# A gated block with a mixture of experts: shared units behind the last expert, all experts through zeroed sums

**Profile.** How to read it: one execution, slowest core, us unless ns; L and a number is a source line. 1 busy time by engine, 2 the same in 40 slices (tenths; PEclk the granted TensorE clock), 3 DMA queues, 4 the chain that set the end, 5 groups by cost and what they waited for, 6 DMA issues and landing times.

```text
span 362.1 us, 5101 instructions
## 1 busy us (share of the span) xinstructions
PE 309.8 (86%) x1578; PEld 255.4 (71%) x1578; DVE 212.3 (59%) x522; ACT 124.6 (34%) x353; POOL 197.5 (55%) x232
## 2 busy tenths in 40 slices
PE   3898767899999899978939949999999998999860
PEld 1898756789988689857727636677777676776850
DVE  3689984877699896796054211132433443478286
ACT  2438346822772006630456000333122332432000
POOL 2899967384888668827744750022514433684200
PEclk9999969699999999996978988999999999999895
DMA  5989999820111201104981013057769999679796
GB/s 178 292 280 297 268 369 359 225 78 32 65 57 44 67 32 62 57 16 136 276 241 43 2 37 95 0 155 169 171 142 275 277 310 228 104 106 256 192 339 216
DMA packets 52890, 59.27 MB, mean 164 GB/s; under 512 B 6618, under 2 KB 48470, under 8 KB 52864
## 3 DMA queue, kind: packets, MB, share of 16 engines
q1 hardware_dynamic: 42336, 47.24, 43.8%
q0 software_dynamic: 7248, 8.56, 12.3%
q10 hardware_dynamic: 3280, 3.15, 2.6%
HBM read 36.83 MB, written 26.81 MB: 176 GB/s over the span
## 4 chain that ended last, share of the span: by engine, by line
PE 39%; DVE 20%; DMA 15%; issue 15%; another core or an unknown queue 5%; ACT 2%; SPq 2%; POOL 1%; DVEq 0%; ACTq 0%; POOLq 0%
DMA expert_sum<-arena,ide 9%; PE pg L1058 8%; PE pu L1058 7%; DVE arena L777 5%; PE Y L1046 3%; PE Y L1210 3%; PE Y L1048 3%; PE Y L1047 3%; PE pu L1089 3%; DVE arena L769 3%; DMA shared<-expert_sum 2%; PE pg L1089 2%; DMA arena<-in_ctx_dram 2%; DVE arena L766 2%
## 5 line engine op out<-in xcount | busy, mean ns | idle before, releaser
L472 POOL DMA_INDIRECT expert_sum<-arena,ide x29 | 45.0, 1552 | 79.0 <-DVE arena L957 58.6
L395 POOL DMA_INDIRECT dispatched<-rows,dsu x64 | 63.7, 995 | 34.0 <-issue 19.4
L385 POOL TENSOR_TENSOR arena<-arena 128x256 f32<-128x256 f32 x96 | 57.8, 638 | 4.3 <-ACT arena L486 3.9
L1046 PE MATMUL Y<-arena 128*128 128x192 f32 x128 | 33.8, 347 | 9.3 <-DVE arena L769 9.3
L777 DVE TENSOR_REDUCE arena<-arena 128x128 f32<-128x1024 f32 x32 | 38.7, 1211 | 0.2
L943 DVE TENSOR_TENSOR arena<-arena,Y 128x176 f32<-128x176 f32 x32 | 10.8, 338 | 47.1 <-ACT arena L683 45.3
L676 ACT ACTIVATE arena<-Y,wn 128x128 f32<-128x128 f32 x64 | 20.0, 364 | 44.2 <-PE Y L1201 37.6
L549 ACT ACTIVATE silu<-pg 128x512 f32<-128x512 f32 x20 | 11.9, 595 | 61.4 <-PE pg L1058 61.4
L1048 PE MATMUL Y<-arena 128*128 128x192 f32 x128 | 32.7, 339 | 0.0
L1047 PE MATMUL Y<-arena 128*128 128x192 f32 x128 | 32.7, 339 | 0.0
L787 DVE TENSOR_TENSOR act<-silu,pu 128x512 f32<-128x512 f32 x20 | 13.7, 684 | 30.9 <-PE pu L1058 18.3
(11 more groups left out here) (179 smaller groups left out, 641.4 us busy)
## 6 DMA issues: line engine op xcount, KB each, us to landing
dispatched<-zrow SPq DMA_DIRECT2D x1, 4624.0 KB, 21.4
arena<-dispatched SPq DMA_DIRECT2D x32, 144.5 KB
expert_sum<-zrow SPq DMA_DIRECT2D x2, 2176.0 KB, 17.5
shared<-expert_sum SPq DMA_DIRECT2D x8, 512.0 KB, 7.3
arena<-in_L_ffn_w_gate_dram SPq DMA_DIRECT2D x22, 176.0 KB
arena<-in_L_ffn_w_up_dram SPq DMA_DIRECT2D x22, 176.0 KB
arena<-in_L_ffn_w_down_dram SPq DMA_DIRECT2D x22, 176.0 KB
arena<-taps SPq DMA_DIRECT2D x4, 512.0 KB, 5.9
```

What stands on the lines that cost most here:

```text
L385: ins = pool.tensor_tensor(o[:, :, blk], i0, i1, ALU.mult)
L395: pool.indirect_dma_start(buf, bass.IndirectOffsetOnAxis(ap=dsu[:, t % 2, j:j + 1], axis=0), rows[:, t % 2, j // K, :], None, bounds_check ...
L472: pool.indirect_dma_start(accs[a], bass.IndirectOffsetOnAxis(ap=ide[:, e % NO:e % NO + 1], axis=0), ye[:, e % NO, :], None, compute_op=ALU ...
L1046: pe.matmul(yv[:, 0], TT[:, h, P:L], kvv[:, 0], start=True, stop=True)
```

**Old kernel.**

| | us |
|---|---|
| timed, median of 3 (lowest, highest) | 349.8 (349.69, 349.81) |
| span of the profiled execution | 362.1 |
| PE busy in it | 309.8 |
| VectorE busy | 212.3 |
| ScalarE busy | 124.6 |
| POOL busy | 197.5 |

**Reference program.**

```python
x = x + tanh(g_xattn) * xattn(ctx, ctx, layernorm(x), ssm_kernel, D, 8)
inp = layernorm(x)
n = w_norm * (inp * rsqrt(mean(inp * inp) + 1e-6))        # 2048 tokens
probs = softmax(n @ w_router); w_topk, sel = top_k(probs, 4)  # 32 experts
# each expert e takes the first CAP = 128 tokens that chose it
y[e] = (silu(buf[e] @ w_gate[e]) * (buf[e] @ w_up[e])) @ w_down[e]   # F = 176
out = zeros.at[tok].add(y * w_topk)
sh = silu(n @ sw_gate) * (n @ sw_up) @ sw_down            # FS = 704
out = out + sigmoid(n @ w_shared_gate) * sh
x = x + tanh(g_ffn) * (inp + out)
```

**Modification.**

- The units 32 to 39 no longer stand between the experts. They run after expert 31 (`UNITS_END`).
- The one-hot matrices, the halves and `own` are gone. All 32 experts are added in DRAM.
- `x_sb` stays what it is: base plus the down units so far. Nothing is written from it to a sum; all three sums are zeroed at the start.
- `sum_of` gives all three sums for e < 21, then sums 0 and 1. Sum 2 is complete after expert 20.
- Sum 2 is loaded behind the token load of expert 31 and added to `x_sb` under the experts 25 to 31 (`add_sum`, L946 of the changed kernel), then sum 0 and sum 1 are loaded in eight pieces each; their adds stand between the uses of the units. The sums lie where the weights of slots 5 to 15 were. For that, experts 28 to 31 take the slots 0 to 3 again, loaded when experts 16 to 19 are through (`slot_of`).
- Batches 12 and 13 of the down units keep their banks pu and pg, 14 and 15 write to two banks of Y, so none of the four waits for VectorE. These four uses are the last work of VectorE.

```diff
-OPEN, CLOSE, OWN = 15, 24, 3
-ADDED = E - OWN
-OHN = 512
-ONEHOT_AT = 24
+CLOSE, MIX = 21, 25
+SPENT = E - 4
...
-        onehot = sb("onehot", [P, OWN, B * S], F32R)
...
+        sums = [c[0][:, at:at + B * L].rearrange("p (b l) -> p b l", l=L) for at in (B * L, 0, c_slots - B * L)]
...
-        y_split = [swgu[LO].rearrange("p c f -> p (c f)")[:, i * NY:(i + 1) * NY].rearrange("p (e l) -> p e l", l=L) for i in range(2)]
-        sums = [shared[:, 2 * NY + i * B * L:2 * NY + (i + 1) * B * L].rearrange("p (b l) -> p b l", l=L) for i in range(3)]
...
-        def down_out(b):
+        def down_out(gs, b):
+            if gs == G - 1 and b >= 2:
+                return Y[:, b - 2, 0:L]
             return (pu, pg)[b % 2][:, 0:L]
...
-        FINE = (2, 1, 1)
+        FINE = (2, 2, 1)
         fin_sem = [[sem(f"sum{a}_in{i}") for i in range(FINE[a] * G)] for a in range(3)]
 
         def sum_of(e):
-            if e < OPEN:
-                return 1 + e % 2
             return e % 3 if e < CLOSE else e % 2
+
+        def slot_of(e):
+            return e % NW if e < SPENT else e - SPENT
+
+        def fills(e):
+            return sum(slot_of(i) == slot_of(e) for i in range(e + 1))
 
         def adds_before(e):
             return 16 * sum(sum_of(i) == sum_of(e) for i in range(e))
 
         def all_added(a):
-            return 16 * sum(sum_of(e) == a for e in range(ADDED))
+            return 16 * sum(sum_of(e) == a for e in range(E))
...
-            sp.dma_start(accs[0][B * S:, :], zrow[:, 0:L]).then_inc(s["acc_init"], 16)
-            for a in accs[1:]:
+            for a in accs:
                 sp.dma_start(a.rearrange("(n p) l -> p n l", p=P),
                              zrow[:, 0:L].rearrange("p (o r) -> p o r", o=1).broadcast_to([P, ACCR // P, L])).then_inc(s["acc_init"], 16)
             for e in range(NPRE):
...
-            PACE = range(E - NW)
             for e in range(E):
-                if e == len(UNITS_EXPERT):
-                    sp.wait_ge(s["down_used"], GB * G)
-                    for i in range(G):
-                        sp.dma_start(accs[0][i * GB * S:(i + 1) * GB * S, :].rearrange("(b p) l -> p b l", p=P),
-                                     x_sb[:, GB * i:GB * (i + 1), :]).then_inc(s["base_in"], 16)
-                for j in range(E - NW):
-                    if PACE[j] == e:
-                        sp.wait_ge(s["e_y"], e + 1)
-                        weights(j + NW)
+                if e + NW < SPENT:
+                    sp.wait_ge(s["e_y"], e + 1)
+                    weights(e + NW)
+                if NW <= e < NW + E - SPENT:
+                    sp.wait_ge(s["e_y"], e + 1)
+                    weights(e - NW + SPENT)
                 if e + NX < E:
                     sp.wait_ge(s["e_yout"], e + 1)
                     load_xe(e + NX)
...
             load_sum(2)
+            load_sum(0)
             load_sum(1)
-            load_sum(0)
...
-            pool.iota(iota_t, pattern=[[1, OHN]], base=0, channel_multiplier=0, allow_small_or_imprecise_dtypes=True
-                      ).then_inc(s["iota_ready"], 1)
             pool.wait_ge(s["acc_init"], 48)
-            for e in range(ADDED):
+            for e in range(E):
                 a = sum_of(e)
-                if e == OPEN:
-                    pool.wait_ge(s["base_in"], 16 * G)
...
-            def y_high(e):
-                act_e.wait_ge(s["e_yout"], e + 1)
-                act_e.activation(y_split[HI][:, e - ADDED], ye[:, e % NO, :], ACT.Copy).then_inc(s["y_high"], 1)
-
             e_xT(0)
             e_xT(1)
             for e in range(E):
                 e_silu(e)
                 if e + 2 < E:
                     e_xT(e + 2)
-                if 1 <= e <= len(UNITS_EXPERT):
-                    silu(UNITS_EXPERT[e - 1])
-                if e >= ADDED + 2:
-                    y_high(e - 2)
-            y_high(E - 2)
-            y_high(E - 1)
+            for n in UNITS_END:
+                silu(n)
             for i in range(2 * G):
-                act_e.wait_ge(s["fin_add"], i + 1)
+                if i < 2 * (G - 1):
+                    act_e.wait_ge(s["fin_add"], i + 1)
+                else:
+                    act_e.wait_ge(s["down_used"], GB * (G - 1) + 2 * (i - 2 * (G - 1)) + 2)
                 act_e.dma_start(out[2 * i:2 * i + 2].rearrange("b s l -> s b l"), x_sb[:, 2 * i:2 * i + 2, :]).then_inc(s["out_done"], 16)
...
-                if e < ADDED:
-                    dve.tensor_copy(ide[:, e % NO:e % NO + 1], xe[:, e % NX, ROW - 1:ROW])
+                dve.tensor_copy(ide[:, e % NO:e % NO + 1], xe[:, e % NX, ROW - 1:ROW])
                 dve.tensor_scalar(ye[:, e % NO, :], y_out(e), xe[:, e % NX, L + e:L + e + 1], None, ALU.mult
                                   ).then_inc(s["e_yout"], 1)
 
-            def onehot_part(i, k):
...
-            def y_low(e):
...
+            def x_pair(i):
+                return x_sb[:, 2 * i:2 * i + 2, :]
+
+            pair_mark = {}
+
+            def add_sum(a, i):
+                dve.wait_ge(fin_sem[a][i * FINE[a] // 2], 16)
+                return dve.tensor_tensor(x_pair(i), x_pair(i), sums[a][:, 2 * i:2 * i + 2], ALU.add)
...
-                if e < len(UNITS_EXPERT):
-                    use(UNITS_EXPERT[e])
-                for k in range(4 * OWN):
-                    if ONEHOT_AT + k // 2 == e:
-                        onehot_part(k // 4, k % 4)
-                if e > ADDED:
-                    y_low(e - 1)
-            y_low(E - 1)
-
-            dve.wait_ge(s["base_in"], 16 * G)
-            for i in range(2 * G):
-                dve.wait_ge(fin_sem[2][i // 2], 16)
-                dve.wait_ge(fin_sem[1][i // 2], 16)
-                k = mark(dve.tensor_tensor(x_pair(i), sums[1][:, 2 * i:2 * i + 2], sums[2][:, 2 * i:2 * i + 2], ALU.add))
-            after(k)
...
-            for i in range(2 * G):
-                dve.wait_ge(fin_sem[0][i], 16)
-                two[i] = mark(dve.tensor_tensor(x_pair(i), x_pair(i), sums[0][:, 2 * i:2 * i + 2], ALU.add))
-                if i:
-                    add_own(i - 1)
-            add_own(2 * G - 1)
+                if e == MIX - 1:
+                    dve.wait_ge(s["base_ready"], G)
+                    dve.wait_ge(s["down_used"], GB * (G - 1))
+                if MIX <= e < MIX + 2 * G - 1:
+                    pair_mark[0, e - MIX] = mark(add_sum(2, e - MIX))
+            pair_mark[0, 2 * G - 1] = mark(add_sum(2, 2 * G - 1))
+
+            def add_first(i):
+                after(pair_mark[0, i])
+                pair_mark[1, i] = mark(add_sum(0, i))
+
+            use(UNITS_END[0])
+            use(UNITS_END[1])
+            for i in range(G):
+                add_first(i)
+            use(UNITS_END[2])
+            for i in range(G, 2 * G):
+                add_first(i)
+            use(UNITS_END[3])
+            for i in range(2 * (G - 1)):
+                after(pair_mark[1, i])
+                add_sum(1, i).then_inc(s["fin_add"], 1)
+            for i in range(2 * (G - 1), 2 * G):
+                after(pair_mark[1, i])
+                pair_mark[2, i] = mark(add_sum(1, i))
+            for i in range(2 * (G - 1), 2 * G):
+                after(pair_mark[2, i])
+                for half in range(2):
+                    use(UNITS * (G - 1) + NJ + 2 * (i - 2 * (G - 1)) + half)
...
-                if b >= 2:
+                if b >= 2 and gs == G - 1:
+                    pe.wait_ge(s["e_act"], E)
+                elif b >= 2:
                     pe.wait_ge(s["down_used"], GB * gs + b - 1)
...
-                pe.wait_ge(gu_sem[e % NW], 32 * (e // NW) + 32)
+                pe.wait_ge(gu_sem[slot_of(e)], 32 * fills(e))
...
-                if e < len(UNITS_EXPERT):
-                    unit(UNITS_EXPERT[e])
-
-            def own(i, b, e):
-                for part in (HI, LO):
-                    ins = pe.matmul(own_out(i)[:, b * L:(b + 1) * L], onehot[:, e, (2 * i + b) * S:(2 * i + b + 1) * S],
-                                    y_split[part][:, e], start=(e == 0 and part == HI), stop=(e == OWN - 1 and part == LO))
-                return ins
-
-            pe.wait_ge(s["down_used"], GB * G)
-            pe.wait_ge(s["e_xT"], E)
-            pe.wait_ge(s["onehot_done"], OWN)
-            pe.wait_ge(s["y_low"], OWN - 1)
...
+            for n in UNITS_END:
+                unit(n)
```

63 lines of the change are left out of this document (14 added, 49 removed).

**Forecast.** No single bound: a chain of waits, PE 39%, VectorE 20%, DMAs 15%. Terms -22.3 - 2.5 + 0.5 - 26.9 (old tail) + 33.1 (new tail) = -18.1 us; 349.8 - 18.1 = 331.7 us, range 323 to 341.

**Effect.** Run time went down by 4.8%.

| | median, us (lowest to highest) | ratio to before [95%] |
|---|---|---|
| before, four runs | 349.81 (349.69 to 349.91) | |
| after, four runs | 334.33 (330.06 to 336.80) | 0.9524 [0.9465, 0.9584] |

The change makes the kernel 4.8% faster (4.2% to 5.4%). All ratios leave out runs that fell into a second, slower state of the chip, so they are not the quotients of the medians. The medians are 15.5 us apart where 18.1 were forecast; 334.3 lies within the range and 2.6 us above the forecast of 331.7, just outside the likeliest case's own 328 to 334. The runs of after spread over 6.7 us, those of before here over 0.2, so the tenths of these differences say little.

What follows compares the result with a forecast made beforehand.

Steps and rivals of the forecast that it cites:

- the likeliest case: The forecast time of 331.7 us, taken as 328 to 334 us, with a chance of 0.45.
- Step 1: Expert loop: with the units taken out, expert 31 ends 22.3 us earlier; a shift only, the units return behind it.
- Steps 2 and 3: Expert loop: gaps for transfers fall from 3.5 to 1.0 us (-2.5); sum 2 loaded and added there costs +0.5 us.
- rival of slow transfers: First experts become bound by transfers, with 5 us or more beyond the forecast gaps: 337 to 341 us; chance 0.14.
- the port: VectorE's two-input adds each hold one POOL scatter 0.69 us, four on either sum's chain: +2.8 us, 334.5 us; chance 0.09.
- Step 2's last sentence: At experts 16 to 19, loads of weights 28 to 31 are spread over 10 us and have a quiet queue.
- step 4: Behind expert 31: adds in DRAM land by 318.9 us, PE idles 6.2 us, down units take 2.79 us each.
- Step 5: First down unit after PE's idle time runs at half clock, 5.58 us instead of 2.79: +2.8 us.
- Step 6: Start: the larger zero fill makes SyncE's queue 5.4 us later; cost 0 to 1 us, taken as 0.
- Sums earlier: Tail: adds in DRAM keep to 4.5 us, pieces land early, PE never idles: 322.8 to 328 us; chance 0.20.
- Half clock to the end: Tail: half clock lasts to the end of the down units: +8.4 us, 340 us; chance 0.05.
- The adds in DRAM as the bound: Adds in DRAM at 7.9 us throughout set the end: 353.4 us; break-even at 7.6 us an add; chance 0.05.

Runs made afterwards that it cites:

- The fillers: The changed kernel with 110, then 50, transposes that nobody reads put ahead of the down units on PE: 335.79 us, then 331.07 us.
- both orders together: The changed kernel with gate/up uses ahead of sum 0's adds, sum 2 added behind unit 33's use, sum 1's last two adds behind the last uses: 328.74 us.
- before's second profile: The kernel before the change, profiled once more with no edit: 348.4 us (one run).
- uses first: The changed kernel with VectorE's uses of all four gate/up units put ahead of the adds of sum 0: 328.2 us, ratio 0.9431.

**Why the prediction was right, and where it was off.**

**Step 1, units out of the loop: right.** The pace is 2.495 us an expert from expert 0 on (220.17, 222.67, ...), and no transfer slows the first twelve. With the units between the experts again their price is 22.3 us to the tenth, and the gain is gone whole.

**Steps 2 and 3: right in sum, with luck in it.** The gaps between expert 0 and expert 28 are (291.16 - 220.17) - 28 x 2.495 = 1.1 us, where 1.0 and 0.5 were forecast, and the wait for VectorE's first add of sum 2 was not seen on PE. The last product ends 77.1 us into the stretch (77.6 forecast). The backlog of step 2 shows as two distances near 3.0 us (252.66 to 255.62 to 258.59); the chain puts 9.27 us there on a load of tokens. Both distances, 2.96 and 2.97 us, are over the 2.8 that the prediction named as the sign of its rival of slow transfers, and after is at the kind end: the same code had 1.0 to 3.6 us of such gaps in ten profiles. So the mechanism of step 2 was right, and its 1.0 us a low guess within its own bounds, not a measured constant. The adds of sum 2 under the experts, put at 0, cost PE 0.4 us over the last three experts and hold two scatters (see the port).

**Step 2's last sentence and step 4, the adds in DRAM: the miss.** "The loads of weights 28 to 31 ... have a quiet queue" was wrong. They are issued at 262 to 270 us, the window of 268 to 274 us has a DMA share of 1.09 and 298 GB/s, and there an add takes as long as in any crowded queue: expert 19's lands 6.9 us after its issue, and expert 21's, to the same sum, has to wait for it, 278.34 - 270.65 = 7.7 us from start to start. Its idle time is put down to VectorE, but VectorE had long been done; the run without sum 2 has the same wait, and with three sums at this place it is gone. That it is the weights that fill the queue rests on the window; no run left them out. Expert 22's add, of sum 0, is queued behind it on POOL until 280.18, and then the load of sum 2 slows it: 7.2 us until expert 24's can start (287.33), and 8.2 us on sum 1 (282.93 to 291.13). I had counted one slow add of sum 0, but no hold-up ahead of it. So expert 24's add starts 9.9 us ahead of the last product's end instead of 14.3. The three even experts behind it follow at 5.2 us each instead of 5.7 (0.8 us of held scatters included), and expert 30's add starts 5.7 us behind that end where 2.7 was forecast. About half of these 3.0 us came back: the first piece of sum 0 was there 3.9 us after the landing of expert 30's add (306.71 to 310.61), not 4.8, and the pieces behind it followed a little faster. The last add in DRAM landed 88.4 us into the stretch, where 85.5 was forecast and 88.6 had been named as the sign of being wrong. The act of unit 34 ends 17.3 us behind the last product (15.8 forecast): **+1.5 us**, the largest term of the miss within the stretch.

**Step 5, the clock: right.** 7.94 us of idle time, then 5.50 us at a granted clock of 0.51 (5.58 at 0.50 was forecast), and full clock from 320 us on. The fillers showed the cause: PE busy up to 0.71 us before the unit, clock 1.00. After 1.23 us of idle time (no adds of 29 to 31) the clock stayed at 1.00 as well; after 2.28 us (both orders together) the unit took 4.66 us.

**Step 4, the down units: slightly under-sized.** In a row a down unit takes 2.98 us (320.16 to 323.14, and 6.03 for the last two) and not the 2.79 of the earlier trace rows, where another kind of work followed: +0.4 us over four units with the first one's 5.50. The sum of the stretch is then 77.07 + 17.34 + 0.15 + 14.44 + 0.52 = 109.5, forecast 108.0.

**Step 6, the start: not more than 1.4 us.** Expert 0's down product starts at 218.77 in before's second profile, at 220.17 in after and at 218.4 to 220.2 in the ten experiments, whose zero fills are the same. The last ctx load went out at 69.87 us (69 to 71 forecast). The zero fill may cost up to 1.4 us and may cost nothing.

**What is left.** Of the 2.6 us between forecast and median 1.5 are found in the stretch (-0.5 up to the last expert, +1.5 up to the act of unit 34, +0.4 in the down units). Another 0.8 fits before's stretch, which was that much longer in the profile that the sum was made against (125.9) than in the second one (125.1); which of the two the timed runs resemble isn't known, and up to 1.4 us of the start (step 6) would have to be set against it. That only 0.3 us remain is chance, with runs that spread over 6.7 us.

**The rivals.** *Sums earlier* fell: PE idled 7.94 us. With VectorE's queue in this order it came near only where adds were left out. *Transfers* fell: the gaps were 1.1 us, and 3.6 at most in the ten profiles, where it asked for 6. *Half clock to the end* fell at 320 us. *The adds in DRAM as the bound* was right in its mechanism and far from its point: they decide when act of unit 34 comes in after, and in "uses first" they set the end through sum 1, but 13 or more adds of 7.6 us each would have been needed for a loss, and the median from issue to landing was 6.1 us with 3.7 at best. *The port:* two scatter instructions start well within an add of VectorE, and these are the long ones. An add between them, and a scatter of before's second profile, bear on the rule as well.

```profile
292.76 0.68 DVE L946 TENSOR_TENSOR x_sb<-x_sb,arena 128x512 f32<-128x512 f32 x1
...
296.44 0.68 DVE L946 TENSOR_TENSOR x_sb<-x_sb,arena 128x512 f32<-128x512 f32 x1
...
297.81 1.28 DVE L946 TENSOR_TENSOR x_sb<-x_sb,arena 128x512 f32<-128x512 f32 x2
```

```profile
306.68 1.72 POOL L472 DMA_INDIRECT expert_sum<-arena,ide  x1 [0.30 <-DVE arena L957]
```

The scatters of 292.98 and 297.94 take 1.90 and 1.98 us instead of 1.55; the VectorE add that was running had 0.46 and some 0.5 us to go. Without sum 2 no scatter takes more than 1.60 us. By the rule of the Trainium skill ("SBUF — State Buffer", section "SBUF: two separate sides") the two exclude each other for a whole instruction, and the trace agrees in one direction only: a scatter is held for about what is left of the add beside it. The other direction it doesn't show: the add of 296.44 runs inside the scatter of 295.68 to 297.23 and takes 0.68 us as any other. And an add with two SBUF inputs is not the only cause: in before the 1.72 us above stand beside a one-hot write (306.51 to 307.38). My rival priced it wrongly: it took four adds on either sum's chain to hold a scatter for their whole length, 2.8 us, and two on that of sum 0 did, for 0.35 and 0.43 us. This 0.8 us was on the path to the act of unit 34, and the forecast had nothing for it. With the adds moved behind the experts only expert 31's scatter was long (1.87 us, as the adds then stood beside it); that run's theory of the port had expected none.

**What to carry to other kernels.**

Work that needs nothing from the last loop is best kept for the time in which the loop's results travel: here moving the same eight units from between the experts to behind them took 15.9 us off the stretch (125.4 to 109.5). In the queue of the engine that feeds PE, put what PE waits for ahead of what waits for a transfer (6.0 us here, behind the last expert), since a wait for data holds up all that stands behind it, and PE came back from its idle time at half its clock (5.50 us for a unit of 2.98). Before calling a queue quiet, list every transfer that is issued in the stretch, also those that were moved there; the next add in DRAM to the same sum could start 4.5 to 5 us after one in a quiet queue, once 6, and 7 to 8 us after one beside such transfers. And compare experiments stage by stage: here the part that no edit touched differed by up to 2.6 us between profiles, as much as some of the effects.

**What was not expected of the hardware.**

An idle time can be put down to an engine that was long done: POOL waited with expert 21's add for a landing, and the profile named VectorE. A down unit of twelve products takes 2.98 us in a row with others and 2.79 us where transposes follow; the cause stays open. And the changed kernels vary from run to run by 2 to 7 us, where before stayed within 0.2 us in the runs beside after, though it spread over 5 to 6 us on other chips. The traces show a part of it, the gaps of 1.0 to 3.6 us between the experts, where the queue of weights and tokens runs behind; what sets the rest wasn't tried.
